# The first attention's batch 0 prepared inside the feed-forward, with the block maxima in PSUM

## The diff under test

The tiles, weights and semaphores that prepare batch 0 of the first attention move into a class `Early`, which is allocated ahead of the feed-forward. The feed-forward's block now loads the attention's weights, projects q, k and v of batch 0 before its own first layer, splits q and k on GpSimd, fills the stacked operands and stores the first 48 columns of the key mask. GpSimd's part of it stands before and within the first four batches (`beside`). The block maxima move from SBUF to the first columns of PSUM banks that the feed-forward already has, and TensorE's first layer gets one more wait, on the shift that reads them. The silu moves into the attention's block, in two halves. Batch 1's preparation stays in the attention, now between batch 0's first rounds of maxima. The biases of q and k are loaded in 4 DMAs where there were 32.

```diff
+def put_parts(sp, part, dst, n, groups, put):
+    for at, count, k, parts in groups:
+        src = part[:, n, k:k + 1, :].to_broadcast([P, count, TOK]) if parts == 1 else part[:, n, k:k + count, :]
+        sp.dma_start(dst[at:at + count].rearrange("a s d h t -> (s d h) a t"), src).then_inc(put, 16)
...
-        am = sb("ffn_amax", [P, 32])
+        amx, am = pT[:, 0:32].bitcast(F32), [pF[2 * s][:, 0:32] for s in range(2)]
...
             # ffn, sync
+            sp.dma_start(e.xst[:].rearrange("p (t d) -> p t d", t=TB), XN[:, 0:TB, :]).then_inc(e.staged, 16)
+            for w, into in ((Wq, e.wq0), (Wk, e.wk0), (Wv, e.wv)):
+                sp.dma_start(into[:], w).then_inc(e.w_in, 16)
...
+            e.q_parts.wait(sp, 0)
+            put_parts(sp, e.part, qs_d, 0, Q_GROUPS, e.q_put)
+            e.k_parts.wait(sp, 0)
+            put_parts(sp, e.part, ks_d, 1, K_GROUPS, e.k_put)
...
+            for group in range(2):
+                heads = slice(4 * group, 4 * group + 4)
+                for half in range(2):
+                    rows = slice(HALF * half, HALF * half + PARTS)
+                    sp.dma_start(e.KS[0][rows, heads, :], ks_d[0:6, half, :, heads].rearrange("a d h t -> a d (h t)")).then_inc(e.k_stacked[group], 16)
...
             # ffn, gpsimd
+            g.memset(e.one[:], 1.0).then_inc(e.v_set, 1)
+            g.wait_ge(e.w_in, 16 * loads)
+            for w, into in ((e.wq0, e.wq), (e.wk0, e.wk)):
+                for half in range(2):
+                    g.tensor_copy(...).then_inc(e.w_ordered, 1)
+            for t in e.V:
+                g.memset(t[:], 1.0).then_inc(e.v_set, 1)
+            g.memset(e.KS[0][:], 1.0).then_inc(e.k_ones, 1)
+
+            def beside(quarter):
+                if quarter == 0:
+                    split(0, e.q_in, e.q_parts)
+                    split(1, e.k_in, e.k_parts)
+                elif quarter == 1:
+                    g.memset(e.QS[0][:], 0.0).then_inc(e.q_zeroed, 1)
+                elif quarter == 2:
+                    g.memset(e.QS[1][:], 0.0).then_inc(e.q_zeroed, 1)
+                else:
+                    g.memset(e.KS[1][:], 1.0).then_inc(e.k_ones, 1)
...
                     if not (last and quarter == 3):
                         unshift_x(b + 1)
+                    if first:
+                        beside(quarter)
...
             # ffn, vector
-                round_blocks(step, v, xn, None, blocks(bigx[:]), am[:, 0:16], ccx[:])
+                round_blocks(step, v, xn, None, blocks(bigx[:]), amx, ccx[:])
...
-                    round_blocks(step, v, pair(H, s), None, blocks(big[s][:]), am[:], cc[s][:])
+                    round_blocks(step, v, pair(H, s), None, blocks(big[s][:]), am[s], cc[s][:])
...
             # ffn, scalar
+            a.copy(e.XT[:], pF[0][:]).then_inc(e.xT_in.sem, 1)
+            qk_in(0, pF[1], e.q_ready, e.q_in)
+            qk_in(1, pF[2], e.k_ready, e.k_in)
...
-            a.activation(G[:].rearrange("p t d -> p (t d)"), G[:].rearrange("p t d -> p (t d)"), ACT.Silu).then_inc(silued, 1)
-            a.wait_ge(silued, 1)
...
             # ffn, tensor: layer1
                 gelued.wait(pe, i - 2)
+                h_shifted.wait(pe, i - 2)
...
             # attention0, sync
-            stage(0)
...
-            put_q(0)
-            put_k(0)
-            stage(1)
-            stack(0, 0, 0)
-            stack(0, 0, 1)
             put_q(1)
             put_k(1)
             m_rows(0, 0, 0)
...
             # attention0, scalar
-            x_in(0)
-            q_evac(0)
-            k_evac(0)
-            v_evac(0, 0)
             x_in(1)
             q_evac(1)
             k_evac(1)
+            silu(0)
             m_evac(0)
+            silu(1)
...
             # attention0, tensor
-            turn_x(0)
-            project(0, wq, q_ready)
...
+            for m in range(NM):
+                max_round(0, 0, 0, 0, m)
+            pe.wait_ge(tail_made, 3)
             turn_x(1)
+            for m in range(NM):
+                max_round(0, 0, 1, 1, m)
             project(1, wq, q_ready)
+            for m in range(NM):
+                max_round(0, 0, 2, 2, m)
             q_in.wait(pe, 1)
             project(1, wk, k_ready)
+            for m in range(NM):
+                max_round(0, 0, 3, 3, m)
             k_in.wait(pe, 1)
-            batch_stacked(0, 0)
-            batch_stacked(0, 1)
-            for p in range(PAIRS):
-                for m in range(NM):
-                    max_round(0, 0, p, p, m)
             turn_m(0)
```

More of the change, by code:

```diff
@@ L343, in bias_parts, with __init__ @@
             step.then(v.tensor_tensor(rest, src, parts[k], ALU.subtract))
-def ffn(nc, NB, XN, G, KM, identb, w_fc, b_fc, w_proj, b_proj, xs_d):
+class Early:
+    def __init__(self, nc, c):
+        HEADS, DH, UH = 16, 8, 8
+        sb = lambda name, shape, dt=F32: c.enter_context(nc.sbuf_tensor("a0_" + name, shape, dt))
+        sem = lambda name: c.enter_context(nc.semaphore("a0_" + name))
+        tally = lambda name: Tally(sem(name))
+        self.wq, self.wk, self.wv = (sb(f"w{n}", [P, P]) for n in "qkv")
+        self.wq0, self.wk0 = (sb(f"w{n}_given", [P, P]) for n in "qk")
+        self.bqk = sb("bqk", [P, 2])
+        self.rows = sb("rows", [P, 3, P])
+        self.one = sb("one", [P, P])
+        self.xst = sb("xn_staged", [P, TOK])
+        self.XT = sb("xT", [P, TOK])
+        self.F = sb("qk", [P, 2, TOK])
+        self.part = sb("parts", [P, 2, 3, TOK], BF16)
+        self.rest = sb("rest", [P, TOK])
+        self.QS = [sb(f"QS{i}", [P, UH, TOK], BF16) for i in range(2)]
+        self.KS = [sb(f"KS{i}", [P, UH, TOK], BF16) for i in range(2)]
+        self.V = [sb(f"V{i}", [P, TB, HEADS * (DH + 1) + 32 - (DH + 1)]) for i in range(2)]
+        self.w_in, self.w_ordered, self.v_set = sem("w_in"), sem("w_ordered"), sem("v_set")
+        self.k_ones, self.q_zeroed, self.q_ones = sem("k_ones"), sem("q_zeroed"), sem("q_ones")
+        self.staged, self.puts_seen, self.ones_put = sem("staged"), sem("puts_seen"), sem("ones_put")
+        self.mask_made, self.mask_stored, self.mask_row = sem("mask_made"), sem("mask_stored"), sem("mask_row")
+        self.x_turned, self.xT_in = tally("x_turned"), tally("xT_in")
+        self.q_ready, self.q_in, self.k_ready, self.k_in = tally("q_ready"), tally("q_in"), tally("k_ready"), tally("k_in")
+        self.q_parts, self.k_parts, self.v_ready, self.v_in = tally("q_parts"), tally("k_parts"), tally("v_ready"), tally("v_in")
+        self.q_put, self.k_put = sem("q_put"), sem("k_put")
+        self.q_stacked, self.k_stacked = ([sem(f"{n}_stacked{i}") for i in range(2)] for n in "qk")
@@ L385, in ffn @@
         pY = ps("ffn_pY", [P, TB, P])
+        amx, am = pT[:, 0:32].bitcast(F32), [pF[2 * s][:, 0:32] for s in range(2)]
         w_in, b_in, b_put, zeroed = sem("ffn_w_in"), sem("ffn_b_in"), sem("ffn_b_put"), sem("ffn_zeroed")
         cleared = sem("ffn_rows_cleared")
-        w_turned, wT_in, silued = sem("ffn_w_turned"), sem("ffn_wT_in"), sem("ffn_silued")
+        splits = sem("ffn_split_steps")
+        w_turned, wT_in = sem("ffn_w_turned"), sem("ffn_wT_in")
         dve = sem("ffn_dve_steps")
+        e = early
+        Wq, bq, Wk, bk, Wv, bv, gamma, beta = given_a0
+        HALF, PARTS, DH, UH, VC = P // 2, 48, 8, 8, 9
+        loads = 3 + 4 + 3
+        mask, maskT = e.part[:, 0, 0, 0:KNOWN], e.part[0:KNOWN, 1, 0, 0:P]
         x_rounded, x_turned, xT_in, y_out = (Tally(sem("ffn_" + n)) for n in ("x_rounded", "x_turned", "xT_in", "y_out"))
@@ L407, in _ @@
             sp.dma_start(brow[:, HID:], b_proj.rearrange("(o n) -> o n", o=1)).then_inc(b_in, 16)
+            sp.dma_start(e.xst[:].rearrange("p (t d) -> p t d", t=TB), XN[:, 0:TB, :]).then_inc(e.staged, 16)
+            for w, into in ((Wq, e.wq0), (Wk, e.wk0), (Wv, e.wv)):
+                sp.dma_start(into[:], w).then_inc(e.w_in, 16)
+            for n, vec in enumerate((bq, bk)):
+                for s in range(2):
+                    sp.dma_start(e.bqk[64 * s:64 * s + 64, n:n + 1],
+                                 vec.rearrange("(s h d o) -> s d h o", s=2, h=UH, o=1)[s],
+                                 allow_slow_non_contiguous=True).then_inc(e.w_in, 16)
+            for n, vec in enumerate((bv, gamma, beta)):
+                sp.dma_start(e.rows[:, n], vec.rearrange("(o n) -> o n", o=1).to_broadcast([P, P])).then_inc(e.w_in, 16)
             sp.wait_ge(dve, 5)
@@ L418, in _ @@
                 sp.dma_start(into[:, n:n + k], zeros[:, 0:k * P].rearrange("p (n d) -> p n d", n=k)).then_inc(cleared, 16)
-            sp.wait_ge(cleared, 16 * len(clears))
+            e.q_parts.wait(sp, 0)
+            put_parts(sp, e.part, qs_d, 0, Q_GROUPS, e.q_put)
+            e.k_parts.wait(sp, 0)
+            put_parts(sp, e.part, ks_d, 1, K_GROUPS, e.k_put)
+            e.x_turned.wait(sp, 0)
+            sp.dma_start(e.xst[:].rearrange("p (t d) -> p t d", t=TB), XN[:, TB:2 * TB, :]).then_inc(e.staged, 16)
@@ new lines, in _ @@
```

(167 more changed lines are left out.)

41 lines of the change are left out of this document (16 added, 25 removed).

## The computation

```python
x = L0_attn_x                                   # (16, 512, 128) float32
xn = _layernorm(x)
s = _L0_attn_ref(xn, ...)                       # 16 heads of 8, causal, keys masked where a token's sum is 0
g = _silu(_L0_ffn_ref(xn, ...))                 # 128 -> 512 -> 128, gelu between
x = x + s * g
...                                             # a second attention and a routed feed-forward

def block_quant(v, m_bits, bk):                 # ahead of both matmuls of the feed-forward, blocks of 32
    vb = v.reshape(*lead, K // bk, bk)
    amax = jnp.max(jnp.abs(vb), axis=-1, keepdims=True)
    e = jnp.floor(jnp.log2(jnp.maximum(amax, tiny)))
    scale = jnp.exp2(e - m_bits)
    q = jnp.round(vb / scale) * scale
    ...

def _attention(x, Wq, bq, Wk, bk, Wv, bv, gamma, beta):
    Q = relu(x @ Wq + bq); K = relu(x @ Wk + bk); V = relu(x @ Wv + bv)
    scores = einsum('bqhd,bkhd->bhqk', Qh, Kh) / sqrt(dh)
    ...                                         # key mask, causal mask, softmax, attn @ V, layer norm
```

## Baseline

| | |
|---|---|
| time, median of 3 | 2835.0 us (2826.99 to 2849.75) |
| the profiled execution | 2841.1 us, span 2839.4 us |
| mean granted TensorE clock of the span | 0.904 |
| busy over the span: PE, DVE, ACT, POOL | 83%, 71%, 51%, 58% |
| feed-forward, first DMA issue to last gate copy | 137.13 to 328.77 us |
| stretch 170 to 210 us: PE, DVE, ACT, POOL busy; granted clock | 26.83, 34.10, 19.37, 25.23 of 40 us; 0.69 |
| silu over the whole gate | 330.08 to 337.11 us |
| stretch 350 to 400 us: PE, DVE, ACT, POOL busy; granted clock | 24.42, 11.61, 6.84, 14.65 of 50 us; 0.50 |

### Profiler output for the unedited kernel

The page is one execution under the profiler, slowest core; times in us unless marked ns, Lnnn a source line. Parts: engine busy times, 40 slices in busy tenths (PEclk is TensorE's granted clock), DMA queues, the critical chain, the costliest instruction groups (busy, mean ns, idle before and its releaser), DMA issues. The chain is left out here.

```text
span 2839.4 us, 62374 instructions
## 1 busy us (share of the span) xinstructions
PE 2362.7 (83%) x21055; PEld 1573.4 (55%) x21055; DVE 2011.6 (71%) x4978; ACT 1442.9 (51%) x2408; POOL 1645.7 (58%) x2070
## 2 busy tenths in 40 slices
PE   1656468787888787879999999978988999999997
PEld 1534234444444443746666666648985666666664
DVE  8788537787878788267666666636755878778785
ACT  3434426455556555335555555536764555555553
POOL 4556522333333332236888888764545888888886
PEclk6766659899999999689999999988998999999998
DMA  2030031323232321301211111123330222222222
GB/s 61 8 132 0 9 104 62 112 65 110 68 108 70 111 67 60 108 9 32 55 46 44 52 44 54 38 82 96 104 89 24 68 62 64 69 63 60 71 54 65
DMA packets 200233, 184.57 MB, mean 65 GB/s; under 512 B 36736, under 2 KB 163777, under 8 KB 200002
## 3 DMA queue, kind: packets, MB, share of 16 engines
q1 hardware_dynamic: 191824, 164.98, 19.8%
q0 software_dynamic: 8192, 16.79, 1.9%
HBM read 105.65 MB, written 69.60 MB: 62 GB/s over the span
## 5 line engine op out<-in xcount | busy, mean ns | idle before, releaser
L1874 DVE CUSTOM_DVE_ANT_0 a_scored<-a_pMax,a_causal 128x128 bf16<-128x128 f32 (+3 forms) x1024 | 449.9, 485 | 336.5 <-PE a_pMax L2092 318.1
L1088 DVE TENSOR_REDUCE a_max<-a_pair_banks 128x2 f32<-128x1024 f32 (+3 forms) x512 | 404.4, 819 | 177.6 <-PE a_pair_banks L655 165.7
L1783 ACT ACTIVATE a_PT<-a_pST 128x1024 f32<-128x1024 f32 (+1 forms) x384 | 339.0, 883 | 307.2 <-PE a_pST L2082 297.5
L1012 ACT ACTIVATE a_PT<-a_pair_banks 128x1024 f32<-128x1024 f32 (+1 forms) x384 | 334.7, 884 | 304.2 <-PE a_pair_banks L655 303.2
L1701 POOL TENSOR_SCALAR_AFFINE_SELECT a_PT<-a_PT 128x256 f32<-128x256 f32 x512 | 207.7, 417 | 217.8 <-ACT a_PT L1783 192.6
L2100 PE MATMUL a_pO<-a_PT,a_V 128*64 128x512 f32 (+3 forms) x2048 | 306.1, 441 | 12.6 <-POOL a_PT L1701 12.6
L1719 POOL TENSOR_TENSOR a_SM<-a_PT 128x768 f32<-128x768 f32 x128 | 235.0, 1836 | 10.7
L1309 PE MATMUL a_pair_banks<-a_QS,a_KS 64*128 64x512 bf16 (+3 forms) x1024 | 143.7, 320 | 106.0 <-DVE a_max L1088 55.2
L2100 PEld LDWEIGHTS a_pO<-a_PT,a_V 128*64 128x64 f32 x2048 | 136.1, 137 | 168.2 <-issue 120.8
L1723 POOL TENSOR_TENSOR a_SM<-a_SM,a_PT 128x512 f32<-128x512 f32 x128 | 209.4, 1636 | 10.7
L937 POOL TENSOR_TENSOR a_half_less<-a_mv,a_fixed 128x4 f32<-128x4 f32 x30 | 6.1, 202 | 354.5 <-DVE a_y L1130 354.4
(11 more groups left out here) (344 smaller groups left out, 6519.6 us busy)
## 6 DMA issues: line engine op xcount, KB each, us to landing
a_rden<-inverse_sums_dram SPq DMA_DIRECT2D x128, 256.0 KB, 4.0
a_KS<-k_parts_dram SPq DMA_DIRECT2D x64, 224.0 KB
a_QS<-q_parts_dram SPq DMA_DIRECT2D x64, 192.0 KB
m_x<-x_sorted_dram SPq DMA_DIRECT2D x71, 128.0 KB, 2.2
y_sorted_dram<-m_y SPq DMA_DIRECT2D x71, 128.0 KB, 1.8
x_sorted_dram<-ffn_zeros SPq DMA_DIRECT2D x17, 512.0 KB, 5.4
q_parts_dram<-a_parts SPq DMA_DIRECT2D x16, 384.0 KB, 2.6
k_parts_dram<-a_parts SPq DMA_DIRECT2D x16, 384.0 KB
```

What stands on the lines that cost most here:

```text
L1012: a.activation(PT[p][:, :, at:at + w], score_bank[k][:, :, 0:w], ACT.Exp, scale=SCALE).then_inc(exped.sem, 1)
L1088: last = v.tensor_reduce(MX[:, :, p, j], max_bank[m][:, :, at:at + (j + 1) * P], AX.X, ALU.max, negate=True)
L1783: a.activation(PT[s.q % 2][:, :, k * TOK:k * TOK + w], pST[:, :, 0:w], ACT.Exp, scale=SCALE).then_inc(exped.sem, 1)
L1874: last = v.tensor_tensor_reduce(scored[:, cc, at:at + w], pMax[:, cc, at:at + w], causal[:, TOK - w:], -1.0, 3e38, ALU.add, ALU.min, MX[pa ...
```

## Timing with the edit

The kernel now needs 1.7% less time.

The changed kernel takes 2791.8 us (2785.9 to 2793.9) where the kernel before takes 2838.4 us (the median of four executions, of which the forecast knew three): a ratio of 0.983, 95% interval 0.981 to 0.985, about 47 us. The profiled executions have spans of 2784.1 and 2839.4 us, 55.3 us apart.

What follows compares the result with a forecast made beforehand. It took the seam as pure latency and VectorE, busy 34.1 of 40 us, as setting the feed-forward's pace. Gains of 47 us at the seam and 13 us in the feed-forward sum to 60 us: 2775 us, range 2745 to 2802.

Steps and rivals of the forecast that it cites:

- the seam: Between feed-forward and first attention: pure latency of 59.6 us leaves the path save about 2.5 us; net 47 us gained.
- 13 us gained in the feed-forward: Feed-forward net: about 25 us saved over 15 batches, against GpSimd's new work, about 3 us late and 9 us lost.
- gave back 10 us: First attention: batch 1's turn and projections cost about 6 us, puts and silu meeting mask rows and exponentials about 4.
- The tiny operations: Feed-forward, VectorE: two operations on the maxima stop waiting for GpSimd, falling from 453, 749, 313 and 538 to about 180 ns.
- 1.7 us per batch, over 15 batches about 25 us: Feed-forward: tiny operations save 19.5 us per 120 us; TensorE, also waiting for the shift, keeps just inside the shorter period.
- 12 us lost to GpSimd's new work: Feed-forward: copies and memsets before the first batch, about 3 us late; splits and memsets in batches 0 to 3, 9 us lost.
- The rival, TensorE's new wait in series with every half: Feed-forward: first layer, turn, second layer and shift in series add 2 us to each of 32 halves; 2850 us; no chance given.

## Review

### Why the total was nearly right and one of its two terms was not

The forecast was 2775 us in a range of 2745 to 2802, as the sum of 47 us gained at the seam between feed-forward and attention and 13 us gained in the feed-forward. Measured: 2791.8 us. In the traces the seam gave 56.0 us, and the feed-forward lost 2.3. So the forecast was 9 us too low at the seam and 15 us too high in the feed-forward; that the two misses nearly cancel in the total is luck.

**The seam: the mechanism right, the gain larger than forecast.** The main cause of the measured outcome is that the work between the last gate copy and the first row maxima left the path. From the start of the last gate copy (ScalarE's copy of a batch's result out of PSUM) to the first copy of the turned maxima the kernel took 73.4 us and now takes 17.4. With only silu moved and the biases loaded in 4 DMAs, that stretch was 56.0 us and the kernel took 2817.4 us where the one before took 2839.3; so 17.4 us of the 56 are these two small parts, and 38.6 us are the preparation of batch 0: its projections, splits and trips through DRAM. The forecast gave back 10 us, for batch 1's projections between the maxima and for a clash of puts, silu and mask rows. Here a term was mis-sized: from the first maximum to the copy of the turned maxima it takes 15.1 us where it took 13.2 (388.39 to 401.55 before, 332.52 to 347.58 after), and from there to the first copy of an output 27.4 us where it took 26.4. That is 2.9 us, not 10.

**The tiny operations: right.** The two tiny operations of each rounding, which work on the block maxima, were forecast to fall to about 180 ns once the maxima lie in PSUM, and take 174 to 200 ns.

**"1.7 us per batch, over 15 batches about 25 us": this step failed.** The saving on the tiny operations, per operation from the two traces of ten batches, is 20 x (472 + 333 - 200 - 191) + 10 x (747 + 568 - 182 - 174) ns = 17.9 us, so 1.8 us per batch as forecast. But the wait for GpSimd did not go away; a part of it moved to the next instruction, the shift. Before, none of the 20 shifts met an operation of GpSimd, as the tiny operations ahead of them had waited it out. Now each of the 20 takes 1450 ns in the mean where it took 1225, and each of 10 shifts of x 755 where 692: 5.1 us given back. The ten batches gained 11.1 us by their gate copies, 1.1 per batch (0.9 by the period of VectorE's maxima), and the other 1.7 us go mostly to longer waits before the next maxima: 14.4 us in all where it was 12.5. Of these, 1.4 us are a second wait that came with the maxima in PSUM, VectorE's on the copy of the turned x, which the forecast does not name. With the maxima moved alone, in the kernel before, the shift was 1446 ns, the feed-forward 13.7 us shorter and the kernel 2824.7 us where 2839.3 were measured beside it. That the second SBUF input of the shift was what made it wait is shown by the run in which that number was read from PSUM instead: the means are 1221, 686 and, for GpSimd's unshift of x, 1047 ns, all as in the kernel before, and the six shifts that still met an unshift of x took 1.22 us.

The timeline of the changed kernel shows one such meeting:

```profile
214.32 1.91 POOL L592 TENSOR_TENSOR ffn_hq<-ffn_big,ffn_magic 128x1024 bf16<-128x1024 f32 x1
...
214.94 2.37 DVE L332 TENSOR_TENSOR ffn_big<-ffn_h,ffn_magic 128x1024 f32<-128x1024 f32 x1
```

GpSimd's instruction ends at 216.23 us, and the shift ends 1.08 us later, nearly its whole 1.22 us: it does not run slowly, it waits and then runs. Eleven of the 20 shifts of the ten batches started over 0.15 us before GpSimd's operation was done, and each of them ended 1.07 to 1.09 us behind it. The Trainium skill, in "SBUF — State Buffer", section "SBUF: two separate sides", says that VectorE and GpSimd share one pair of ports as an exclusive lock, which a VectorE instruction in a two-port mode or with two SBUF inputs needs, the second kind only against a GpSimd instruction that reads SBUF. This trace agrees: 216.23 to 217.31 us.

**"12 us lost to GpSimd's new work": too small, and in part on the wrong engine.** In the changed kernel the first gate copy comes 10.7 us late and the batches up to number 3 lose 1.7 us more. But with the maxima put back in SBUF the feed-forward took 210.7 us where the kernel before took 191.1, so the preparation alone costs 19.7 us there. The forecast took the memsets as work on GpSimd only, while with the maxima in SBUF a tiny operation of VectorE took 4.42, 4.43 and 3.61 us at the three of them. The maxima in PSUM give 17.4 us back in the changed kernel (210.7 to 193.4), more than the 13.7 alone, because they also spare VectorE that wait: up to VectorE's maxima of x in batch 6, behind the last memset, they save 7.9 us against 4.0 alone, and from there to batch 15 8.2 against 8.0.

The forecast also put TensorE's own part of the preparation at nothing. In the changed kernel TensorE projects q and k ahead of turning the feed-forward's weights (153.31 us where it was 148.89), and v not ahead of the first layer but between the two halves of batch 0. The last of v's instructions, the second half's first layer and gelu, and the next unshift:

```profile
165.60 0.79 PE L766 MATMUL ffn_pY<-a_rows,a_one 1*128 1x128 f32 x2
...
166.33 0.61 PE L735 MATMUL ffn_pF<-ffn_w_T,ffn_xqT 128*128 128x512 bf16 x1
...
168.25 1.09 ACT L658 ACTIVATE ffn_h<-ffn_pF 128x512 f32<-128x512 f32 x2 [6.22 <-PE ffn_pF L736]
...
173.40 1.91 POOL L592 TENSOR_TENSOR ffn_hq<-ffn_big,ffn_magic 128x1024 bf16<-128x1024 f32 x1 [1.22 <-DVEq L638]
```

The same gelu before:

```profile
158.35 1.08 ACT L519 ACTIVATE ffn_h<-ffn_pF 128x512 f32<-128x512 f32 x2 [0.62 <-PE ffn_pF L575]
```

The first half's gelu is 4.3 us late (160.94 for 156.64) and the second half's 9.9. GpSimd waits for VectorE, and so for this gelu, before its second unshift of hidden values (173.40 us where it was 164.37).

**The rival, TensorE's new wait in series with every half: did not happen.** With the maxima in PSUM the first layer waits 0.8 us in all for VectorE's shift in ten batches (20 halves) of the changed kernel, where the rival has 2 us in each half.

So of the 53.7 us that the traces place, the two small parts of the seam give 17.4, the maxima in PSUM 17.4, and moving the whole preparation gives 38.6 - 19.7 = 18.9 us net. Put the other way, half of what the preparation's move gained at the seam was paid for in the feed-forward. The remaining 1.6 us between the spans are not located. The medians bear this out only roughly: 2839.3 us, 2817.4 with the small parts alone, 2804.7 with the preparation moved as well and the maxima in SBUF, 2791.8 with everything, so steps of 22, 13 and 13 us. The single executions of these kernels spread by 8 to 17 us, so the times do not show that the three shares are equal; the traces place them.

What stays open is how the first batch's 10.7 us divide exactly. Beside TensorE's projections, which wait for GpSimd's copies of the weights, GpSimd's first unshift of the hidden values starts at 170.28 us where it did at 160.81, straight behind its six split operations, and one memset falls before that gate copy. The waits above point to the projections first; no run took any of these away.

### What to carry to other kernels

Before work is moved into an earlier stage, price it there by the engine that runs it and by what that engine holds up on others: here 38.6 us hidden at the seam cost 19.7 us in the stage that hid them. Look for cheap parts in a serial head first; four DMAs for thirty-two and a moved activation brought as much as the whole move net. Count what the moved work does on every engine: here v's projections on TensorE, priced at nothing, stood in front of half a batch. And when a wait is taken from a small instruction, look at the next one on the same engine: it may inherit the wait, and here moving its second input to PSUM freed it too.

### What the runs showed of the hardware

A GpSimd memset and a GpSimd operation that reads SBUF hold up different VectorE instructions. With the maxima in SBUF, a VectorE operation of 32 elements with one SBUF input took 4.42 us, behind an unshift and a memset of 3.51 us. In the changed kernel, the shift with two SBUF inputs started inside such a memset and took its undisturbed 1.22 us (and 1.23 us at 204.17 us, inside the last memset):

```profile
179.98 3.50 POOL L547 MEMSET a_QS<- 128x4096 bf16 x1
...
181.15 1.22 DVE L332 TENSOR_TENSOR ffn_big<-ffn_h,ffn_magic 128x1024 f32<-128x1024 f32 x1
```

The same operation of 32 elements with both operands in PSUM took 0.20 us in each of its 32 instances in the changed kernel, nearly all of them beside a running operation of GpSimd. The Trainium skill, in "VectorE: DVE Perf Modes", section "Why PSUM operands drop a tier", says that the two-port mode needs both SBUF read ports and that an operand in PSUM rules it out. For operations this short PSUM cost little here: 32 elements took 0.18 us in SBUF with GpSimd idle (159.01 us of the kernel before) and 0.20 in PSUM, 16 elements 0.17 and 0.18. The wait is mutual: GpSimd's unshift of x took 1411 ns in the mean where it took 1047, and 1047 again once the shift read its number from PSUM.
